# Dense first layer: summed-key product moved behind the outer products, plain-copy wait split from the masked one, scores of two tiles one slot later

### What does this kernel compute?

```python
xn = _layernorm(x, axis=-1)
# _L0_attn_ref: 16 heads of 8, q and k rotated, then
Q = jax.nn.relu(q)
K = jax.nn.relu(k)
kv_state = jnp.einsum('blhd,blhm->blhdm', K, v)
kv_cumsum = jnp.cumsum(kv_state, axis=1)
k_cumsum = jnp.cumsum(K, axis=1)
numerator = jnp.einsum('blhd,blhdm->blhm', Q, kv_cumsum)
denominator = jnp.einsum('blhd,blhd->blh', Q, k_cumsum)[..., None]
out = numerator / (denominator + EPS)
s = out.reshape(b, l, dim) @ wo
# _L0_ffn_ref: softmax router, two of 8 experts a token
h = jax.nn.silu(jnp.einsum('td,ehd->teh', xt, W1)) * jnp.einsum('td,ehd->teh', xt, W3)
out = jnp.einsum('teh,edh->ted', h, W2)
g = _silu(jnp.einsum('te,ted->td', cw, out))
x = x + s * g
```

### What does the change do?

The product with the summed keys `kp`, with its wait, is taken out of the step `cum` into a step of its own, `cum_k`, behind `outer` on slot 41. The states product waits for the plain copy of q alone, and the wait for the masked copies stands behind it; `score` keeps the wait for its own bank. For tile 0 the scores move from slots 49 and 51 to 50 and 52 and their masks from 50 and 52 to 51 and 53, for tile 1 all are ten slots on (60, 62 and 61, 63 in place of 59, 61 and 60, 62); tiles 2 and 3 keep theirs. `qkT_copy` goes to the slot of the transposes. `av` keeps its slots, 54 and every ten on.

```diff
-ATTENTION = {40: ["kp"], 41: ["cum", "outer"], 42: ["den_a"], 43: ["states", "den_b"], 85: ["oT_copy"], 86: ["wo"], 87: ["s0"]}
+TILE0 = (46, 56, 65, 75)
+ATTENTION = {40: ["kp"], 41: ["cum", "outer", "cum_k"], 42: ["den_a"], 43: ["states", "den_b"], 85: ["oT_copy"], 86: ["wo"], 87: ["s0"]}
 for t in range(T):
-    for at, name in ((32 + 2 * t, "qkv0"), (33 + 2 * t, "rope"), (45 + 10 * t, "qk_T"), (46 + 10 * t, "qkT_copy"),
-                     (49 + 10 * t, "scores_a"), (50 + 10 * t, "mask_a"), (51 + 10 * t, "scores_b"), (52 + 10 * t, "mask_b"),
+    for at, name in ((32 + 2 * t, "qkv0"), (33 + 2 * t, "rope"), (45 + 10 * t, "qk_T"), (45 + 10 * t, "qkT_copy"),
+                     (TILE0[t] + 4, "scores_a"), (TILE0[t] + 5, "mask_a"), (TILE0[t] + 6, "scores_b"), (TILE0[t] + 7, "mask_b"),
                      (54 + 10 * t, "av")):
         ATTENTION.setdefault(at, []).append((name, t))
...
                 nc.tensor.matmul(V[:, P:2 * P], onesf[:], qk[:, 1, 0, :], start=False, stop=False, skip_group_check=True)
+
+            def s_cum_k(t):
                 pe.wait_ge(*seen.next("kp_ready"))
                 nc.tensor.matmul(V[:, 2 * P:4 * P], onesf[:], kp[:].rearrange("p t d -> p (t d)"), start=False, stop=True, skip_group_check=True)\
                     .then_inc(sem["cum_ps"], 1)
...
             def s_scores_a(t):
                 pe.wait_ge(*seen.next("qkT0_ready"))
-                pe.wait_ge(*seen.next("qm_ready"))
-                reuse("X0")
                 reuse("V")
                 nc.tensor.matmul(V[:, t * P:(t + 1) * P], states[:, t, :], qkT[:, 0:P], start=(t == 0), stop=False, skip_group_check=True)
+                pe.wait_ge(*seen.next("qm_ready"))
                 score(0, "X0")
                 score(1, "X1")
```

### What does the profiler show before the change?

The page is one execution under the profiler, slowest core; times in us unless marked ns, Lnnn a source line. Parts: engine busy times, 40 slices in busy tenths (PEclk is TensorE's granted clock), DMA queues, the critical chain, the costliest instruction groups (busy, mean ns, idle before and its releaser), DMA issues. The chain is left out here.

```text
span 1380.9 us, 21959 instructions
## 1 busy us (share of the span) xinstructions
PE 1160.2 (84%) x6688; PEld 660.8 (48%) x6688; DVE 953.0 (69%) x2613; ACT 616.8 (45%) x1293; POOL 557.3 (40%) x606
## 2 busy tenths in 40 slices
PE   4999998998999999999989977999688887787520
PEld 2444443443433434433434455688667776676400
DVE  4546867868868768768668654445787976978863
ACT  1424223223323233232322256888676776766410
POOL 0000360350540541532513502525656566656564
PEclk9999999999999999999999998899898998999755
DMA  9953013012012112121159278767475674665411
GB/s 297 306 223 91 20 43 92 25 38 91 32 45 76 36 41 84 38 78 36 38 170 288 72 226 244 251 207 219 152 226 154 213 216 143 203 186 168 147 57 42
DMA packets 155817, 183.59 MB, mean 133 GB/s; under 512 B 16621, under 2 KB 104237, under 8 KB 155078
## 3 DMA queue, kind: packets, MB, share of 16 engines
q1 hardware_dynamic: 139334, 148.83, 33.5%
q0 software_dynamic: 16384, 33.59, 8.6%
HBM read 83.79 MB, written 98.57 MB: 132 GB/s over the span
## 5 line engine op out<-in xcount | busy, mean ns | idle before, releaser
L1176 POOL DMA_INDIRECT y<-y_rows,idxy x256 | 268.6, 1049 | 193.9 <-DMA y<-y_rows,idxy 88.9
L1140 POOL DMA_INDIRECT rows<-xn,idx x256 | 250.6, 979 | 89.6 <-issue 86.6
L1011 ACT ACTIVATE hs<-GY 128x512 f32<-128x512 f32 x176 | 104.9, 596 | 333.1 <-PE GY L766 332.9
L782 PE MATMUL ACC<-hs,wff 128*128 128x512 f32 x352 | 187.5, 622 | 0.0
L766 PE MATMUL GY<-xn0T,wff 128*128 128x512 f32 x352 | 185.8, 610 | 0.0
L1120 POOL TENSOR_TENSOR ppause<-neg_half 128x1 f32<-128x1 f32 x64 | 13.2, 206 | 339.5 <-DVE idx L1470 229.5
L816 PE MATMUL U<-ident,xg 128*128 128x128 f32 x576 | 97.5, 295 | 54.3 <-ACT xT L1027 48.7
L1695 DVE TENSOR_TENSOR y<-y,w8all 128x1024 f32<-128x1024 f32 x32 | 39.2, 1225 | 135.0 <-DMA y<-y_rows,idxy 134.8
L1527 DVE TENSOR_TENSOR hs<-hs,B 128x512 f32<-128x512 f32 x96 | 65.7, 685 | 65.6 <-PE B L772 34.8
L816 PEld LDWEIGHTS U<-ident,xg 128*128 128x128 f32 x576 | 68.3, 149 | 78.7 <-issue 60.3
L772 PE MATMUL B<-xw,wff 128*128 128x512 f32 (+2 forms) x304 | 102.4, 611 | 2.1 <-DVE hs L1527 1.6
(11 more groups left out here) (262 smaller groups left out, 2131.2 us busy)
## 6 DMA issues: line engine op xcount, KB each, us to landing
xg<-rows SPq DMA_DIRECT2D x144, 256.0 KB
y_rows<-ys SPq DMA_DIRECT2D x144, 256.0 KB
rows<-zero SPq DMA_DIRECT2D x2, 12288.0 KB, 47.0
rows<-zero SPq DMA_DIRECT2D x6, 2048.0 KB, 9.5
wd<-in_wd SPq DMA_DIRECT2D x1, 5120.0 KB, 24.5
wff<-in_w SPq DMA_DIRECT2D x3, 1408.0 KB, 9.0
rows<-xn,idx POOLq DMA_INDIRECT x256
y<-y_rows,idxy POOLq DMA_INDIRECT x256
```

The costliest lines, as they stand in the source:

```text
L782: nc.tensor.matmul(ACC[:, :], w2_0[:, v, :], hs[:, v % RH, :], start=(v == 0), stop=(v == U0 - 1))\
L1011: nc.scalar.activation(hs[:, u % RH, :], G[u % 2][:, :], ACT.Silu).then_inc(sem["silu_ready"], 1)
L1140: pool.indirect_dma_start(rows, bass.IndirectOffsetOnAxis(ap=idx[:, t * 8 + k:t * 8 + k + 1], axis=0), xn1[:, t, :], None)\
L1176: pool.indirect_dma_start(y8[:, i % RG, k, :], None, y_d[0:groups * Q * P, :], bass.IndirectOffsetOnAxis(ap=idxy[:, b, t * 8 + k:t * 8 + k ...
```

### How fast was the old version?

| | |
|---|---|
| time, median of 3 runs | 1387.02 us (1383.38 to 1391.71) |
| profiled execution: its time, its span | 1382.76 us, 1380.9 us |
| TensorE (PE) busy, whole span | 1160.2 us (84%) |
| VectorE (DVE) busy | 953.0 us (69%) |
| ScalarE (ACT) busy | 616.8 us (45%) |
| GpSimd (POOL) busy | 557.3 us (40%) |
| stretch from 300 to 700 us, inside the first layer: PE, DVE, ACT, POOL busy | 378.32, 301.02, 130.46, 147.85 us of 400 |
| granted TensorE clock in that stretch | 1.00 of full speed |

### What happened to the run time?

The edit cost 0.76% of the run time.

The change makes the kernel slower: 1398.69 us median (1395.41 to 1400.94, 10 runs) against 1387.25 us (1383.38 to 1391.71, 10 runs), a ratio of 1.0076 with a 95% interval of 1.0058 to 1.0093. The profiled execution after took 1401.16 us over a span of 1399.4 us.

What follows compares the result with a forecast made beforehand. The prediction took TensorE to set the pace in the first layer, busy 378 of 400 us; 12 us for tile 1, less 2 us from the front part and perhaps 1 us absorbed, gave 1396 us, range 1388 to 1402.

Steps and rivals of the forecast that it cites:

- front part: Causal product to tile 0's transposes: outer products fill the summed-key wait, q comes later; 0 to 0.3 us a batch gained, 2 us.
- Tile 0 and the split wait: Tile 0's short wait between scores returns ahead of the product with v, about nothing; the split wait frees nothing.
- absorbed later on: Perhaps 1 us of the added delay would be taken up later in the kernel.
- tile 1 term: Tile 1's second masks fall behind topk0b on VectorE; product with v 1.7 us later in seven batches, 12 us.

### Why was the prediction right, and where its steps were off?

**The main cause: VectorE's router step topk0b got ahead of tile 1's second masks.** In each tile of 128 tokens TensorE computes two pairs of scores, VectorE masks each pair, and TensorE's product with v needs all masks. The step topk0b, work of VectorE for the routing of a later batch, stands on slot 62 and used to run behind tile 1's last masks, which the change moved from slot 62 to 63. I had forecast that the masks would come to stand behind it and that the product with v would come 1.7 us later in seven batches, 12 us in all. It was the cause: the masks began 3.11 us after their scores (478.02 to 481.13) where they had followed after 1.15 us, with topk0b from 478.90 to 481.21 between, and TensorE stood idle for 1.02 us ahead of the product with v. With only tile 1's scores and masks moved the kernel took 1394.74 us against 1386.56 us. With the whole change, but topk0b one slot later and so behind the masks, it took 1390.57 us, where the whole change took 1398.69 us. By the medians that one line gives back 8.1 us; by the two ratios to the kernel before, 1.0076 and 1.0035, it gives back 5.7 us; in the traces the delay at the end of the first layer falls from 14.72 us to 6.79 us.

For most of topk0b's run the masks' operands were there: the second scores were done at 479.53 (478.02 and 1.51 us), 1.60 us before the masks began. Only the order of VectorE's own list stood between. The Trainium skill says on the page "PSUM — Partial Sum Buffer", in the section "Engine vs sequencer instructions", that VectorE's queue is strictly first in, first out; the trace agrees, as the masks waited those 1.60 us behind topk0b with nothing else to wait for.

**The size was somewhat smaller, and one term was missing.** The delay of tile 1 was 1.47 us in most batches, not 1.7 us: topk0b took 2.31 us there (478.90 to 481.21), where I had counted 2.5 us. Not counted at all was the spacing. With one product in place of two between the first and second scores, the second pair waits for the first masks and takes 1.51 us in place of 1.13 us. In the seven batches with topk0b this adds nothing of its own, since the masks wait for topk0b anyway, longer than the scores take. It stands alone in the last batch, which has no topk0b and for which I had counted nothing, with 0.39 us, and it stayed, with 0.38 us in most batches, when topk0b was put behind the masks. So undoing the crossing alone wins back some 1.1 us of the 1.47 us. Together tile 1 costs 10.75 us over the eight batches.

**The front part was the step that failed.** This is the stretch from the causal product, which opens the cumulated keys, to tile 0's transposes of q and k. I had forecast that the outer products would fill the wait for the summed keys, that the divided q would come 0.4 us later, and that 0 to 0.3 us a batch would stay gained, 2 us in all. My own figures left no room for it: q had been ready only 0.33 us ahead of the transposes, so with q 0.4 us later they could not start earlier than before. The turn of one wait into another was right: TensorE was free 1.0 us earlier and then idle for 0.90 us ahead of tile 0's transposes. But nothing stayed: q was divided 0.23 us later (6.41 us behind the causal product in place of 6.18 us), and the stretch took 6.55 us where it had taken 6.51 us. And I had carried one batch's wait over to all eight. In the first and the last batch no step for the routing stands ahead of the summed keys on VectorE, they were ready in time, and there was no wait to fill. The timelines of the first batch, before and after:

```profile
57.67 1.02 PE L627 MATMUL V<-qk,causal 128*128 128x512 f32 x2
58.53 0.38 PE L628 MATMUL V<-qk,onesf 128*128 128x128 f32 x2
58.75 0.60 PE L630 MATMUL V<-kp,onesf 128*128 128x256 f32 x2
...
63.06 0.27 PE L650 MATMUL X<-ident,qk 128*128 128x128 f32 x1
```

```profile
58.29 1.02 PE L628 MATMUL V<-qk,causal 128*128 128x512 f32 x2
...
60.67 0.60 PE L633 MATMUL V<-kp,onesf 128*128 128x256 f32 x2
...
64.74 0.30 PE L653 MATMUL X<-ident,qk 128*128 128x128 f32 x1 [0.90 <-DVE qk L1314]
```

There the outer products only put off the cumulated keys, on which the denominator hangs, and the stretch grew from 5.39 us to 6.45 us. So the front part cost 2.4 us in the trace instead of giving 2 us; with the summed-key product alone behind the outer products the kernel took 1388.95 us against 1386.56 us, a ratio whose interval (0.9998 to 1.0035) just holds no change.

**Tile 0 and the split wait were right in the trace.** I had forecast about nothing: for tile 0 a short wait between the scores goes and comes back ahead of the product with v. The second scores went from 1.51 us to 1.13 us, and 0.38 us came back as idle time. In the kernel with only the split wait, the copy's slot and tile 0's later scores, the causal product, the transposes and the products with v of a batch kept their distances to 0.03 us.

What I had overlooked: tile 0's first masks crossed a router step too, topk0a on slot 50, which had run behind them. VectorE after the whole change, topk0a's first row and then the masks:

```profile
464.47 0.18 DVE L1250 TENSOR_REDUCE sm<-e 128x4 f32<-128x32 f32 x1
...
465.42 1.27 DVE L1323 TENSOR_TENSOR att<-X,causal 128x512 f32<-128x512 f32 x2
```

The masks began 1.44 us after their scores (463.98) in place of 1.16 us (455.91 to 457.07). This crossing cost nothing: TensorE had two products ahead of the second scores, and these then took 1.13 us, without a wait.

**Nothing was absorbed later on**, where I had allowed perhaps 1 us: after tile 1 the delay stays at the same value through tiles 2 and 3 to the end of the batch. Nothing behind tile 1 took it up, so what tile 1 lost counts in full.

That the sum (12, less 2, less 1) came within 3 us of the 1398.69 us is in part luck. In the trace tile 1 and the front part add 10.75 and 2.4 us, together 13.15 us where 9 us were forecast: the tile 1 term, a little too large, worked against the front term, of the wrong sign, and the absorption that did not come. The timed difference, 11.4 us between the medians, lies between the two.

**What stays open.** The split wait, the copy's slot and tile 0's scores alone took 1382.85 us against 1386.56 us (ratio 0.9971, 0.9952 to 0.9991), while the trace has 0.91 us more, not less, at the end of the first layer. No run shows why. Nor do the single profiled executions fit the medians: with the whole change the trace has 14.7 us more at the end of the first layer and 3.8 us more behind it, beside 11.4 us between the medians. Behind the last product with v of the first layer, in code that no edit touched, the profiled executions took 590.7 us before, 594.5 us after, 591.5 us with tile 1's scores and masks alone, 590.1 us with the whole change and topk0b behind the masks, 594.8 us with the summed-key product alone and 592.2 us with neither that product nor tile 1 moved. The mean granted clock in that part was 0.86 of full speed in all six, so at that precision it does not tell them apart. Each figure is of one execution, and the runs of the kernel before alone spread from 1383.38 to 1391.71 us, so this spread need not come from the edits.

### What carries over to other kernels?

A step that is moved by a slot on one engine also moves past what stands in that slot on the engines that serve it: list, for each engine that has a part in it, which steps it now comes behind. Filling a wait gains only if the filled-in work doesn't stand ahead of the next link of the chain, and a wait read in one batch of a loop is to be looked up in the first and the last one too, which lack some of the work that caused it.

### What was not expected?

The bound of a single profile: second parts that are the same in source took from 590.1 to 594.8 us in six programs. Effects of a few us could be placed only by landmarks within a batch, where unchanged stretches repeated to 0.03 us. Even from one batch to the next, shifts of up to 0.4 us came up where no edit acted.
